# Masks of a graph attention layer made two tiles at a time, eight table buffers, and the first head's score row spread by TensorE

**Profile.** How to read it: one execution, slowest core, us unless ns; L and a number is a source line. 1 busy time by engine, 2 the same in 40 slices (tenths; PEclk the granted TensorE clock), 3 DMA queues, 4 the chain that set the end, 5 groups by cost and what they waited for, 6 DMA issues and landing times.

```text
span 947.9 us, 23375 instructions
## 1 busy us (share of the span) xinstructions
PE 914.8 (97%) x9948; PEld 842.7 (89%) x9948; DVE 750.3 (79%) x1085; ACT 715.8 (76%) x723; POOL 41.7 (4%) x55
## 2 busy tenths in 40 slices
PE   6999799999999999999989999999999999999997
PEld 5999799999999999999978888888888888888885
DVE  4997799999999999998878858858576676767570
ACT  4896799999999999999858775756566574748470
POOL 0001000000000000000000260000000000000000
PEclk9999999999999999999999999999999999999999
DMA  7782811111111111112074147565757565657500
GB/s 277 282 294 79 273 48 46 47 47 47 46 47 47 46 47 47 47 47 102 2 302 188 76 180 267 178 222 178 231 187 242 183 220 177 226 184 243 179 31 14
DMA packets 54331, 133.30 MB, mean 141 GB/s; under 512 B 4018, under 2 KB 4018, under 8 KB 50144
## 3 DMA queue, kind: packets, MB, share of 16 engines
q1 hardware_dynamic: 51296, 124.22, 37.7%
q0 software_dynamic: 2560, 7.75, 2.1%
q10 hardware_dynamic: 384, 0.00, 0.0%
HBM read 115.66 MB, written 16.97 MB: 140 GB/s over the span
## 4 chain that ended last, share of the span: by engine, by line
PE 72%; ACT 16%; DVE 4%; issue 3%; DMA 2%; POOL 1%; SPq 0%; POOLq 0%; ACTq 0%; DVEq 0%
PE ps L1115 27%; ACT relu L584 15%; PE ps L1205 14%; PE ps L1339 12%; PE ps L1341 6%; PE ps L1190 4%; PE ps L1196 3%; PE ps L1110 2%; PE ps L1150 1%; POOL slots_dram L497 1%; PE ps L1132 1%; DMA wseq_sb<-in_L_gnn_W_seq_dram 1%; DVE both L825 1%; PE ps L1262 1%; ACT both L576 1%
## 5 line engine op out<-in xcount | busy, mean ns | idle before, releaser
L1205 PE MATMUL ps<-tables,mask 128*128 128x132 f16 x4096 | 354.6, 223 | 9.0 <-DVE mask L877 4.7
L584 ACT ACTIVATE relu<-a_row,steep_b 128x2048 fp8e4<-128x2048 f32 x176 | 334.8, 1991 | 5.9 <-DMA a_row<-s1T_dram 5.9
L1205 PEld LDWEIGHTS ps<-tables,mask 128*128 128x128 fp8e4 x4096 | 314.9, 98 | 11.0 <-issue 5.5
L1190 PE MATMUL ps<-tables,adjT 128*128 128x132 f16 x1536 | 180.6, 223 | 0.1
L1339 PE MATMUL ps<-xT,w_hi 128*128 128x512 f32 x512 | 180.2, 394 | 0.0
L1049 DVE TENSOR_TENSOR w_lo<-w_raw,w_hi 128x2048 fp32r<-128x2048 f32 x64 | 144.6, 2290 | 40.6 <-ACT w_hi L631 35.0
L1190 PEld LDWEIGHTS ps<-tables,adjT 128*128 128x128 fp8e4 x1536 | 145.5, 98 | 0.3 <-issue 0.3
L1341 PE MATMUL ps<-xT,w_lo 128*128 128x256 f32 x512 | 144.7, 283 | 0.0
L877 DVE TENSOR_TENSOR mask<-relu,adjT 128x512 int32<-128x512 int32 x176 | 119.3, 684 | 6.6 <-ACT relu L584 6.6
L631 ACT ACTIVATE w_hi<-w_raw 128x2048 fp32r<-128x2048 f32 x64 | 119.4, 1906 | 0.0
L1339 PEld LDWEIGHTS ps<-xT,w_hi 128*128 128x128 f32 x512 | 96.2, 188 | 22.2
(11 more groups left out here) (173 smaller groups left out, 1272.5 us busy)
## 6 DMA issues: line engine op xcount, KB each, us to landing
w_raw<-in_L_ffn_w_dram SPq DMA_DIRECT2D x64, 1024.0 KB, 5.4
adj_in<-in_adj_dram SPq DMA_DIRECT2D x16, 1024.0 KB, 5.0
a_row<-s1T_dram SPq DMA_DIRECT2D x16, 1024.0 KB, 4.7
slots_dram<-slot_init SPq DMA_DIRECT2D x1, 4128.0 KB, 20.3
slot_rows<-slots_dram SPq DMA_DIRECT2D x16, 258.0 KB, 2.8
x_in<-in_x_dram SPq DMA_DIRECT2D x16, 256.0 KB, 5.1
rows<-in_x_dram SPq DMA_DIRECT2D x4, 1024.0 KB, 9.2
out_dram<-rows SPq DMA_DIRECT2D x16, 256.0 KB
```

Of the source, the lines that this page charges most:

```text
L584: act.activation(relus[n][:], a_row[k][:], ACT.Relu, scale=STEEP, bias=steep_b[:, h, j:j + 1], saturate=False).then_inc(relu_ready, 1)
L1190: ins = pe.matmul(node_ps[:, n, DC:7 * DC].rearrange("p (k b c) -> p k b c", k=2, b=3)[:, :, 0:3:2, :], adjT[:, j, cols].bitcast(F8), tabl ...
L1205: return pe.matmul(node_ps[:, n, at0:at0 + 2 * VC], masks[(h * T + j) % NM][:, cols].bitcast(F8), tables[:, h % NB, j, :], start=first, st ...
```

**Old kernel.**

| | before |
|---|---|
| time, median of 3 | 944.71 us (944.41 to 945.44) |
| profiled execution, its own time | 949.65 us |
| its span | 947.9 us |
| PE busy | 914.8 us (97%) |
| DVE busy | 750.3 us (79%) |
| ACT busy | 715.8 us (76%) |
| masked matmuls (L1205), 128x132 | x4096 |
| linked matmuls, 128x132 (L1190) / 128x66 (L1196) | x1536 / x1024 |
| ACT relu (L584) | x176, mean 1991 ns |
| DVE mask (L877) | x176 from relu, mean 684 ns |
| DVE above (L865) | x80, mean 1280 ns |

**Computes.**

```python
# x [2048, 512], adj [2048, 2048] of zeros and ones, H = 16 heads of DH = 32
def gnn(x, adj, W_seq, a1, a2, W_out, b_out):          # x is layer-normed
    seq = (x @ W_seq).reshape(N, H, DH)
    score1 = einsum('nhd,d->hn', seq, a1)
    score2 = einsum('nhd,d->hn', seq, a2)
    scores = leaky_relu(score1[:, :, None] + score2[:, None, :], 0.2)
    scores = scores + (1.0 - adj)[None] * -65500.0
    attn = softmax(scores, axis=-1)
    hidden = einsum('hij,jhd->ihd', attn, seq).reshape(N, 512)
    return elu(hidden @ W_out + b_out)

x = x + gnn(layernorm(x), adj, ...)
x = x + moe(layernorm(x))      # top-1 of 8 experts, capacity 256, 512 -> 2048 -> 512, gelu
```

**Modification.** Two neighbouring mask tiles become one DVE instruction: the signs of a pair of tiles lie side by side (`relu` for two ACT tiles, `above` for two DVE tiles, `mixed` for one of each), and fourteen mask buffers take the place of twelve. The tiles compared by DVE are now 2, 3, 7, 10 and 11. There are eight table buffers, where there were four, so that two neighbouring heads lie side by side more often for the wide `linked` matmul. The weighed sums are written over the features `seq` of their head, and the denominators into `den`. The row of the first head is spread over the partitions by PE (a matmul with a matrix whose first row is ones), and copied from PSUM by ACT, instead of going through DRAM. At the start, eight matmuls on a constant stand first on PE, DVE links tile 0 ahead of the score weights, and PE multiplies tile 0 ahead of turning tile 1. Layout lines are cut.

```diff
-DVE_TILES = (2, 5, 8, 11, 14)
+DVE_TILES = (2, 3, 7, 10, 11)
...
-    NT, NM, NB = 11, 12, 4
-    assert len(ACT_TILES) == NT
+    NT, NM, NB = 10, 14, 8
+    assert len(ACT_TILES) == NT + 1 and NM % 2 == 0
...
-        relus = [after(f"relu{k}", [P, N], F8) for k in range(NT)]
-        above = after("above", [P, N], U8)
-        hid = at(start_of["above"] + 3072, "hid", [P, T, H, DC], F32)
+        relus = [after(f"relu{k}", [P, 2, N], F8) for k in range(NT // 2)]
+        W_BASE = SIZE - 2 * WC * 2 * FC * D * 4
+        assert cursor[0] <= W_BASE
+        seq = at(W_BASE, "seq", [P, T, D], F32)
+        den = after("den", [P, T, H], F32)
         tables = after("tables", [P, NB, T, 2 * VC], F16)
         both = after("both", [P, T, VC], F32)
-        seq = after("seq", [P, T, D], F32)
+        above = after("above", [P, 2, N], U8)
+        mixed = after("mixed", [P, 2, N], U8)
         a_row = [after(f"a_row{k}", [P, N], F32) for k in range(2)]
         a_row_end = cursor[0]
-        masks = [at(SIZE - (NM - k) * N, f"mask{k}", [P, N], U8) for k in range(NM)]
+        masks = [at(SIZE - (NM - 2 * k) * N, f"mask{k}", [P, 2, N], U8) for k in range(NM // 2)]
...
+        def signs_of(j):
+
+            pair = [i in ACT_TILES for i in (j & ~1, j | 1)]
+            if all(pair):
+                return relus[[i for i in range(0, T, 2) if i in ACT_TILES and i + 1 in ACT_TILES].index(j & ~1)]
+            return mixed if any(pair) else above
...
+            sp.wait_ge(first_row_in, 4)
+
             def load_a(h, k):
                 wait(sp, mask_ready, (h - 1) * T)
                 sp.dma_start(a_row[k][:], s1T_dram[bass.ds(h, 1), :].broadcast_to([P, N])).then_inc(a_row_in[k], 16)
-            load_a(0, 0)
             load_a(1, 1)
...
+            pool.memset(first_row[:], 0.0).then_inc(blank, 1)
+            pool.wait_ge(blank, 2)
+            pool.memset(first_row[0:1, :], 1.0).then_inc(blank, 1)
...
+            def keep_row(g):
+                act.wait_ge(row_spread, g + 1)
+                act.activation(a_row[0][:, g * 512:(g + 1) * 512], ps[:, g, :], ACT.Copy).then_inc(first_row_in, 1)
+            keep_row(0)
+
             act.wait_ge(args_ready, 1)
             act.activation(sumB[2][:], sumB[0][:], ACT.Exp).then_inc(exps_ready, 1)
             act.activation(sumB[3][:], sumB[0][:], ACT.Exp, scale=ALPHA).then_inc(exps_ready, 1)
+            keep_row(1)
             act.wait_ge(args_ready, 2)
             act.activation(ratio[:], sumB[4][:], ACT.Exp, scale=ALPHA - 1.0).then_inc(exps_ready, 1)
+            keep_row(2)
+            keep_row(3)
...
-                act.wait_ge(a_row_in[k], (h // 2 + 1) * 16)
+                if h > 0:
+                    act.wait_ge(a_row_in[k], (h // 2 + k) * 16)
+                else:
+                    act.wait_ge(first_row_in, 4)
                 for n, j in enumerate(ACT_TILES):
                     if h > 0:
-                        act.wait_ge(mask_ready, (h - 1) * T + j + 1)
-                    act.activation(relus[n][:], a_row[k][:], ACT.Relu, scale=STEEP, bias=steep_b[:, h, j:j + 1],
+                        act.wait_ge(mask_ready, (h - 1) * T + (j | 1) + 1)
+                    act.activation(signs_of(j)[:, j % 2, :].bitcast(F8), a_row[k][:], ACT.Relu, scale=STEEP, bias=steep_b[:, h, j:j + 1],
                                    saturate=False).then_inc(relu_ready, 1)
...
+            def link(t, k):
+                dve.wait_ge(deg_ready, t + 1)
+                steps.done(dve.tensor_scalar(lonely[:, k:k + 1], deg[:, k:k + 1], 0.0, None, ALU.is_equal))
+                dve.tensor_scalar(adj_b[k][:], adj_b[k][:], lonely[:, k:k + 1], LINK, ALU.add, ALU.mult).then_inc(adjb_ready, 1)
...
                         ws = ps[:, 3, 0:DK * 2 * H].rearrange("p (k g h) -> p k g h", k=DK, g=2)
+                        link(0, 0)
                         dve.wait_ge(score_weights, 1)
...
-                    dve.wait_ge(deg_ready, t + 1)
-                    steps.done(dve.tensor_scalar(lonely[:, k:k + 1], deg[:, k:k + 1], 0.0, None, ALU.is_equal))
-                    dve.tensor_scalar(adj_b[k][:], adj_b[k][:], lonely[:, k:k + 1], LINK, ALU.add, ALU.mult).then_inc(adjb_ready, 1)
+                    if not isinstance(t, int) or t > 0:
+                        link(t, k)
...
             def weigh(h):
                 dve.wait_ge(sums_free, h * 2 + 4)
                 b4 = both[:].rearrange("p t (b c) -> p t b c", b=2)
                 A = ratio[:, h, :].unsqueeze(2).broadcast_to([P, T, DC])
                 steps.done(dve.tensor_tensor(b4[:, :, 1, :], b4[:, :, 1, :], A, ALU.mult))
-                dve.tensor_tensor(hid[:, :, h, :], b4[:, :, 0, :], b4[:, :, 1, :], ALU.add).then_inc(head_done, 1)
+                dve.tensor_tensor(seq[:, :, h * DH:(h + 1) * DH], b4[:, :, 0, 0:DH], b4[:, :, 1, 0:DH], ALU.add)
+                dve.tensor_tensor(den[:, :, h], b4[:, :, 0, DH], b4[:, :, 1, DH], ALU.add).then_inc(head_done, 1)
...
             def head(h):
                 k = h % 2
 
-                def compare(d):
-                    j = DVE_TILES[d]
-                    wait(dve, mask_ready, h * T + DVE_TILES[d - 1] + 1 if d else (h - 1) * T + DVE_TILES[-1] + 1)
-                    dve.tensor_scalar(above[:], a_row[k][:], neg_b[:, h, j:j + 1], EDGE, ALU.is_gt, ALU.mult).then_inc(above_ready, 1)
-
-                dve.wait_ge(a_row_in[k], (h // 2 + 1) * 16)
-                r = d = 0
-                for j in range(T):
-                    wait(dve, mask_used, h * T + j + 1 - NM)
-                    if j in DVE_TILES:
-                        dve.wait_ge(above_ready, h * len(DVE_TILES) + d + 1)
-                        source, d = above, d + 1
-                    else:
-                        dve.wait_ge(relu_ready, h * len(ACT_TILES) + r + 1)
-                        source, r = relus[r], r + 1
-                    dve.tensor_tensor(masks[(h * T + j) % NM][:].bitcast(I32), source[:].bitcast(I32), adjT[:, j, :].bitcast(I32),
-                                      ALU.bitwise_and).then_inc(mask_ready, 1)
-                    if j == 5 and h > 0:
-                        combine(h - 1)
-                    if j == 7 and h > 0:
-                        weigh(h - 1)
-                    if j == 0 or j - 1 in DVE_TILES and d < len(DVE_TILES):
-                        compare(d)
-                    if h == 0 and j == 3:
-                        values(1)
-                        split(1)
-                    if j == 9 and h + 2 < H:
-                        values(h + 2)
-                    if j == 12 and h + 2 < H:
-                        split(h + 2)
+                def compare(j):
+                    last_use = {2: 11 - T, 3: 11 - T, 7: 7 - T, 10: 3, 11: 3}[j]
+                    wait(dve, mask_ready, h * T + last_use + 1)
+                    dve.tensor_scalar(signs_of(j)[:, j % 2, :].bitcast(U8), a_row[k][:], neg_b[:, h, j:j + 1], EDGE, ALU.is_gt,
+                                      ALU.mult).then_inc(above_ready, 1)
+
+                def mask_pair(j):
+                    pair = (j, j + 1)
+                    wait(dve, mask_used, h * T + j + 2 - NM)
+                    by_dve = sum(i <= j + 1 for i in DVE_TILES)
+                    if any(i in DVE_TILES for i in pair):
+                        dve.wait_ge(above_ready, h * len(DVE_TILES) + by_dve)
+                    if any(i in ACT_TILES for i in pair):
+                        dve.wait_ge(relu_ready, h * len(ACT_TILES) + j + 2 - by_dve)
+                    dve.tensor_tensor(masks[(h * T + j) % NM // 2][:].bitcast(I32), signs_of(j)[:].bitcast(I32),
+                                      adjT[:, j:j + 2, :].bitcast(I32), ALU.bitwise_and).then_inc(mask_ready, 2)
+
+                if h > 0:
+                    dve.wait_ge(a_row_in[k], (h // 2 + k) * 16)
+                else:
+                    dve.wait_ge(first_row_in, 4)
+                compare(2)
+                compare(3)
+                mask_pair(0)
+                mask_pair(2)
+                if h == 0:
+                    values(1)
+                    split(1)
+                compare(7)
+                mask_pair(4)
+                if h > 0:
+                    combine(h - 1)
+                mask_pair(6)
+                if h > 0:
+                    weigh(h - 1)
+                compare(10)
+                compare(11)
+                mask_pair(8)
+                if h + 2 < H:
+                    values(h + 2)
+                mask_pair(10)
+                mask_pair(12)
+                if h + 2 < H:
+                    split(h + 2)
+                mask_pair(14)
...
-                steps.done(dve.reciprocal(rden[:, k, :], hd[:, :, DH]))
+                steps.done(dve.reciprocal(rden[:, k, :], den[:, t, :]))
...
+            keep_awake(0, 8)
...
-            def prepare(t, k):
-                q = 1 - k
+            def turn_tile(t, q):
...
+            def node_products(t, k):
+                if isinstance(t, int) and t == 2:
```

(71 more changed lines are left out.)

**Predicted.** In the heads it took a ring of ScalarE's ReLUs and eviction, then VectorE's combination, to end last. Gains of 0.8 (heads), 3 (first head) and 3 (start), near 7 us, gave 938.0 us, between 933.5 and 942.5.

**Effect.** The edit hardly moved the run time (-0.3%).

| | before | changed |
|---|---|---|
| time, median of 11 | 944.71 us (944.34 to 947.16) | 942.20 us (940.85 to 943.45) |
| ratio | | 0.997, 95% interval 0.9961 to 0.998 |
| span of the execution traced | 947.9 us | 940.3 us |

The changed kernel is 2.5 us faster by the medians; the interval of the ratio allows 1.9 to 3.7 us. The two traces differ by 7.6 us, three times as much: the trace of before is one of the kernel's long executions (947.9 us of span, where its median time of 944.71 less 1.7, the distance of time and span, means 943.0), and a number read from it holds for that execution.

What follows compares the result with a forecast made beforehand.

Steps and rivals of the forecast that it cites:

- The heads, 0.8 us: Sixteen heads of attention: eight table buffers let two more heads take one wide matmul instead of two narrow; about 0.8 us.
- Pairs of masks on VectorE are slack: Heads: pairing spares VectorE eight starts a head, but VectorE already waits for ScalarE, 15.0 us in 280; no time won.
- The first head, 3 us: Hand-over to the first head: its row from PSUM near 100 us, ReLUs before near 104; 3 us counted at dense matmuls.
- The start, 3 us: Kernel start: tile 0 linked earlier, products ahead of turning, 1.5 us; matmuls in front, as much again; 3 in all.
- The idle time: Start: gap of 6.2 us between score weights' matmuls and first products; earlier linking and products should win 1.5 us.
- The matmuls in front: Start: matmuls put in front, if they speed up the first transposes, win as much again as the gap's 1.5 us.
- The strongest way to the other side: Sixteen heads: ScalarE or matrix engine waits 0.71 us each, 11 us against 7, giving 949 us; slower given 0.05.

**Why the prediction was wrong.**

The forecast was 6.7 us faster, as 0.8 from the heads, 3 from the first head and 3 from the start; measured were 2.5 us, and 2.7 when it was repeated (945.20 to 942.46). The direction was right, and 942.20 us lies just inside the range, which ended at 942.5. The sum was not right, and the term that failed is the start.

- **The heads, 0.8 us: right.** A ring is ScalarE's eleven ReLUs, its eviction of the sums, and VectorE's combination of them; the chain of waits passes through it once for a pair of heads. From the first ring to the last eviction the kernel before took 315.29 to 315.31 us in three traces, the changed one, and its variants, 314.48 to 314.49 in five: 0.82 us. Before, three of six pairs of heads held 256 narrow matmuls of 128x66 and took 46.26 to 46.28 us, the others 45.86 or 45.87; in the changed kernel one such pair is left, at 46.26 us, and the two others run wide ones of 128x132 and take 45.86. Over these six pairs TensorE is busy 271.97 us in place of 272.80 and idle 3.61 us in both. No run put the four table buffers back alone.
- **Pairs of masks on VectorE are slack: right.** Over the same six pairs of heads VectorE is busy 254.95 us in place of 260.61, and its wait for ScalarE's eviction grew from 15.0 to 19.8 us in 280. TensorE's wait for VectorE at the start of a head pair stayed at 3.6 us. The Trainium skill, VectorE: DVE Perf Modes, section on the fixed extra latency of instructions that read SBUF, says that each instruction pays a fixed cost once, whatever its size; the trace agrees in that one instruction on a pair of tiles costs less than two on single ones, 1218 ns a record against two times 684, and 1.13 us against 1.20 from start to start.
- **The first head, 3 us: right mechanism, and right for the trace that it was read from.** From the score rows' copies, which end the first stage, to the first ring the changed kernel needs 62.95 to 63.05 us. Before it was 65.87 in the trace that the forecast used, 65.47 in a second and 63.87 in a third with a quicker write of the rows to DRAM. So the gain is 0.8 to 2.8 us, by trace. All of it is the row's trip through DRAM: write and load took 8.33, 7.99 and 6.28 us in these three traces, and 6.65 in a trace of the changed kernel with the row sent through DRAM again, which needed 64.32 us; the rest is 57.5 to 57.7 us in all four. In time, that last kernel took 944.05 us, 1.6 above the changed one (942.46) and 1.9 above it with the old start (942.11).
- **The start, 3 us: this step failed; it won nothing.** The new start alone on the kernel before took 945.84 us beside 945.20 (ratio 0.9994 to 1.0013), and the changed kernel with the old start 942.11 us, no slower than with the new one. The forecast took 1.5 us from the idle time between the score weights' matmuls and the first products, tile 0's, and as much again from matmuls put in front, and counted both as time of the whole kernel. Neither reaches the end of the stage.
  - *The idle time closed, and what came behind it grew.* From the end of the score weights' matmuls to tile 0's products the old start took 6.0 to 6.4 us in three traces, the new one 3.65 in four: the gap was real, and more than the 1.5 us was won there. But from tile 0's products to tile 1's the old start took 4.4 to 4.5 us, the new one 8.4 to 8.6. From the score weights to tile 1's products that is 12.1 to 12.3 us in place of 10.4 to 10.9, and from tile 1's products to the end of the stage all eight traces take 64.0 us. So the path runs through tile 1's products, and tile 0's were moved forward for nothing.
  - *Where the 4 us went.* In the changed kernel TensorE waits 2.74 us for VectorE's remainder of tile 0. The granted clock, 1.00 until 16 us, is 0.54 in the next two, and the 24 products take 5.06 us; with the old start they take 3.09 at a granted clock of 1.00. That is 2.0 us. And because tile 1 is turned behind them, 3.6 us pass to tile 1's products, in place of 1.3: 2.3 more. With matmuls put into the wait the products took 3.1 us again, and tile 1's came 6.7 us behind tile 0's, but the time did not fall (942.87 us), so how much of the total the clock costs stays open.
  - *The matmuls in front sped up the first transposes, and little came of it.* Fourteen of these took 3.25 us in the three traces without them, and 1.75 to 2.35 in four of the five with them. The score weights' matmuls behind them then waited 0.4 to 1.0 us for their own load in these four, and began at 11.2 to 11.6 us, where the old start had 11.0 to 12.3.
  - *How far one execution goes.* In the trace that the forecast used the score weights took 6.91 us, as TensorE ran at about half speed; in a second trace of the same kernel they took 3.79, and the products began 3.8 us sooner. Executions of one kernel so differ by more at this place than the term was worth. The traced execution's span of 947.9 us against a median time of 944.71 was a hint of it.
- **The strongest way to the other side** was that TensorE or ScalarE would wait for pairs in each head; this did not come: the ring kept its period of 45.86 us, and TensorE's idle time its 3.61.

The main cause of the measured outcome: the wide matmuls in two more pairs of heads give 0.8 us, and the first row that no longer goes through DRAM 1.6 to 1.9 us of time, 2.4 to 2.7 in all, which is what was measured; the start gives nothing, as the experiments with it undone and alone show.

**What to carry to other kernels.**

Compare the traced execution's own time with the median of the timed ones before a sum is taken from its rows; where it is longer by as much as the change may win, take a second trace, and see which stretches keep their length. When work is moved forward, follow it to the next point where it must meet the rest (here tile 1's products), since work ahead of that meeting can arrive early for nothing. An engine with waits in its steady state (VectorE, 15 us in 280) turned its saving into a longer wait.

**What the runs showed of the hardware.**

- The same instructions of the start took half or full speed, or some of each, by execution: the score weights' 32 records 6.91, 3.79, 4.63, 3.71 and 4.86 us in five traces of this study. The windows give a granted clock of 1.00 in the stretch of the first, at 12 to 18 us, all the same; only durations tell the half clock there. The Trainium skill, TensorE: Matmul & The Clock Gate, section "Seeing it yourself", warns that on trn2 such clock events have been seen to be unreliable; these records agree.
- The same page of the Trainium skill, part 1 on the clock gate, says that "the default state is throttled, and activity releases the throttle". The traces agree: the matmuls on a constant at 3.48 us ran at 236 ns a record, those at 96.39 at 125.
- In the changed kernel the clock fell soon after TensorE went idle: it ran its last transposes until 15.84 us, and the granted clock was 0.58 in the stretch from 16 to 17 and 0.50 from 17 on, at 1.2 GHz, before the products began at 18.59. It did not take idle time everywhere: in the kernel before with the new start alone it was 0.97 from 13 to 14 us and 0.50 from 14 to 15, in the midst of the score weights' matmuls (11.56 to 16.42), with TensorE busy throughout.
- The write of the score rows to DRAM, 128 KB, took 3.32, 3.17, 1.86 and 1.85 us in four traces, and the first row's load behind it 5.01, 4.82, 4.42 and 4.80; a row that stays on the chip does not vary with them (62.95 to 63.05 us from copies to ring in four traces). The two slow writes belong to the old start and the two quick ones to the new; whether the start or the execution decides it, no run settles.
